# One opening for a two-part kernel, and identity transposes at the end of each recurrent step

## The chip, the cores and the metric

The kernel runs on one core of a Trainium2 chip. The metric is device time in microseconds (us) for one execution. Engines are named TensorE (PE in the profile, its weight loads PEld), VectorE (DVE), ScalarE (ACT), GpSimd (POOL) and SyncE (SP, which here issues all DMAs). They run side by side and meet only at semaphores. PEclk in the profile is the share of full speed that TensorE was granted; in this trace it is 0.50 (1.2 GHz) or 1.00 (2.4 GHz) at any moment, and a figure between is a mean over a stretch.

## The reference

`x` has 8 sequences of 1024 rows of 512 values, `adj` is a 1024 x 1024 matrix that serves twice: as first weight matrix of the recurrence and as mask of the second part. Part one is a recurrence over the 1024 rows, with all 8 sequences side by side:

```python
h = relu(layernorm(x))
def step(memory, token):
    h = gelu(concat([token, memory]) @ adj.T + b1)
    proposed = h @ W2.T + b2
    g = sigmoid(proposed)
    return memory * (1 - g) + proposed * g
x = x + all_memories
```

Part two is a causal attention without softmax, for each sequence by itself:

```python
h = relu(layernorm(x))
z_l, z_g, v = h @ W_lang.T, h @ W_grav.T, h @ W_V.T
A_l = relu(cosine(z_l, z_l)) * off_diagonal
A_g = exp(-|z_g_i - z_g_j|^2 / (2 sigma^2)) * off_diagonal
K = w * rownorm(A_l * adj) + (1 - w) * rownorm(A_g * adj)
x = x + (K @ v) @ W_O.T
```

## The kernel before

All matrix products are made in 16-bit pieces: a weight is split into a high and a low f16 part, a value of the memory or hidden layer into three bf16 parts, so that the result is near f32.

**First opening** (lines 127 to 213, then 267 to 500). A block of its own loads `adj` and `W2`. VectorE takes the largest absolute value of each (lines 182, 185), GpSimd reduces over partitions (155), four small VectorE operations turn that into powers of two, and then 24 *jobs* follow: TensorE transposes four 128 x 128 tiles into one of eight PSUM banks (169), VectorE writes the high part (211) and the low part (213). A barrier ends the block. The next block loads token rows, normalises them (`layer_norm`, 474), transposes them (`give_tokens`, 570), splits them (328 on ScalarE, 480 on VectorE) and multiplies the first chunk's tokens with the token half of the first weight matrix: 96 matmuls of 512 columns (675), taken out by VectorE (496). The second chunk's tokens are normalised and turned behind that.

**The loop** (`step` on TensorE, 629; `step` on VectorE, 502; ScalarE, 338 to 368). 16 chunks of 64 steps, unrolled in pairs of chunks. One step on TensorE, in this order: the first layer, 64 matmuls of 24 columns against `w1m` (565), which wait for the new memory (642, 645); `fill(t, 0)`, three matmuls of 128 columns for the next chunk's token products (584); the second layer, 64 matmuls against `w2t`, which wait for the hidden layer in four groups; `fill(t, 1)`, three more; then `turned(0)` and `turned(1)`. VectorE sums the parts, splits the hidden layer, forms the new memory with a scan (380) and its two rests (398, 404); ScalarE applies Gelu and Tanh.

`turned` (634) does something in 16 of the 64 steps only: for tokens of a coming chunk (steps 21, 25, 29, 37 and the one after each) it turns two 128 x 128 tiles of normalised rows per step (`turn_tokens`, 599); for results (steps 1, 18, 34, 50 and the one after each) two tiles of the history (`turn_rows`, 611). In the other 48 steps TensorE goes from the fill to the wait for the next memory. VectorE has added work in some steps (layer norm pieces from step 4 on, token splits three steps behind a turn, output rows two steps behind).

**Second opening** (789 to 1008). After a barrier SyncE loads `W_lang`, `W_grav`, `W_V`, `W_O` into buffers that later hold rows, then `adj` again and two scalars. VectorE takes maxima (927), TensorE transposes twelve groups (1164), VectorE splits eight of them (945, 947), copies four (954), TensorE multiplies W_V and W_O in f32 (1171), VectorE takes the maximum of that (956) and splits it. Only then are the first sequence's rows normalised (975, 989), turned (1181) and multiplied (1151).

**Second part**: a loop over the 8 sequences. SyncE loads the next sequence's rows by one DMA of 2 MB (810).

The lines around the change, in TensorE's step:

```python
pe.wait_ge(fill_done, done + (1 + START))
fill(t, 1, tok[1 - a])
turned(0)
turned(1)
```

Of the kernel before, what the change touches and what calls it, by code (L numbers as in the profile page):

```python
# [6 lines left out]
F32 = mybir.dt.float32  # L7
F16 = mybir.dt.float16
BF16 = mybir.dt.bfloat16
I32 = mybir.dt.int32  # L10
# [50 lines left out]
def build(nc, x, adj, b1, W2, b2, W_lang, W_grav, W_V, W_O, gate_logit, log_sigma, out):  # L61
    ctx = ExitStack()
    with ctx:
# [12 lines left out]
        ones = sb(ctx, "ones", [P, P])  # L76

# [46 lines left out]
        dve_link = sem("dve_link")  # L124


        with ExitStack() as tmp:
            adj_sb = sb(tmp, "adj_sb", [P, KH, H])
            w2_sb = sb(tmp, "w2_sb", [P, KD, H])
            wmax = sb(tmp, "wmax", [P, 2])  # L130

            jobs = ([("w1t", k, m) for k in range(KD) for m in (0, 4)]
                    + [("w1m", k, m) for k in range(KD) for m in (0, 4)]
                    + [("w2", k, 0) for k in range(KH)])
            block = tmp.enter_context(nc.Block())

            @block.sync
            def _(sp):
                sp.dma_start(adj_sb[:, :, :], adj.rearrange("(m p) k -> p m k", p=P)).then_inc(adj_in, 16)
                sp.dma_start(w2_sb[:, :, :], W2.rearrange("(m p) k -> p m k", p=P)).then_inc(w2_in, 16)  # L140
                with nc.allow_non_contiguous_dma(reason="1536 words, once"):
                    sp.dma_start(b1c[:, :], b1.rearrange("(m p) -> p m", p=P)).then_inc(bias_in, 16)
                    sp.dma_start(b2c[:, :], b2.rearrange("(m p) -> p m", p=P)).then_inc(bias_in, 16)

            @block.gpsimd
            def _(pool):
                pool.memset(ident[:, :], 0.0).then_inc(const_set, 1)
                pool.memset(ones[:, :], 1.0).then_inc(const_set, 1)
                pool.wait_ge(const_set, 2)
                pool.affine_select(ident[:, :], ident[:, :], [[-1, P]], ALU.not_equal, 1.0, base=0,  # L150
                                   channel_multiplier=1).then_inc(const_ready, 1)
                pool.affine_select(off_diag[:, :], ones[:, :], [[-1, P]], ALU.not_equal, 0.0, base=0,
                                   channel_multiplier=1).then_inc(const_ready, 1)
                pool.wait_ge(wmax_ready, 2)
                pool.partition_all_reduce(TWO_W, wmax[:, :], P, bass.bass_isa.ReduceOp.absmax).then_inc(wmax_all, 1)

            @block.tensor
            def _(pe):
                pe.wait_ge(const_ready, 2)
                pe.wait_ge(adj_in, 16)  # L160
                for n, (what, k, m) in enumerate(jobs):
                    if what == "w2" and k == 0:
                        pe.wait_ge(w2_in, 16)
                    if n >= 8:
                        pe.wait_ge(wt_done, n - 7)
                    for i in range(4):
                        src = w2_sb[:, i, k * P:(k + 1) * P] if what == "w2" else \
                            adj_sb[:, m + i, (k + KD * (what == "w1m")) * P:(k + 1 + KD * (what == "w1m")) * P]
                        last = nc.tensor.transpose(bank[n % 8][:, i * P:(i + 1) * P], src, ident[:, :])
                    last.then_inc(wt_ps_ready, 1)  # L170

            @block.vector
            def _(dve):
                n_link = [0]

                def link(ins):
                    n_link[0] += 1
                    ins.then_inc(dve_link, 1)
                    dve.wait_ge(dve_link, n_link[0])

                dve.wait_ge(adj_in, 16)
                nc.vector.tensor_reduce(wmax[:, 0:1], adj_sb[:, :, :], AX.XY, ALU.max,
                                        apply_absolute_value=True).then_inc(wmax_ready, 1)
                dve.wait_ge(w2_in, 16)
                nc.vector.tensor_reduce(wmax[:, 1:2], w2_sb[:, :, :], AX.XY, ALU.max,
                                        apply_absolute_value=True).then_inc(wmax_ready, 1)
                dve.wait_ge(wmax_all, 1)

                e = TWO_W.bitcast(I32)
                s = scl[:, 2:4].bitcast(I32)  # L190
                inv = scl[:, 4:6]
                link(nc.vector.tensor_single_scalar(e, e, EXP_MASK, ALU.bitwise_and))
                link(nc.vector.tensor_scalar(e, e, float(87 << 23), None, ALU.max))
                link(nc.vector.tensor_scalar(s, e, -1.0, float(268 << 23), ALU.mult, ALU.add))
                link(nc.vector.tensor_scalar(inv.bitcast(I32), e, float(-(14 << 23)), None, ALU.add))
                link(nc.vector.tensor_tensor(INV_S12, INV_S12, INV_S2, ALU.mult))
                link(nc.vector.tensor_scalar(HALF_INV_S2, INV_S2, 0.5, None, ALU.mult))
# [1120 lines left out]
```

## Time and profile before

| What | Value |
|---|---|
| median of 3 runs | 6519.73 us (6515.88 to 6520.6) |
| the profiled execution's own time | 6517.29 us |
| its span, first to last instruction | 6515.6 us |
| mean granted TensorE clock | 0.751 |
| busy: TensorE, weight loads, VectorE | 5920.8 us, 4845.5 us, 4797.1 us |
| busy: ScalarE, GpSimd | 2574.9 us, 232.7 us |
| instructions | 347077 |

Busy time is the union of an engine's instructions. A matmul's end is modelled and overlaps the next one's start, so a TensorE that is busy 91% of the span can still have slack; the clock strip and the idle time before a group, with what ended it, say more. Windows are given in us from the start of the span.

### The profile page before, as it was taken

To read this page: it belongs to the slowest core of one execution; us is meant where nothing else is said; L and a number is where in the kernel's file an instruction comes from. 1 tells how busy PE (TensorE), PEld (TensorE's weight loads), DVE (VectorE), ACT (ScalarE), POOL (GpSimd) and SP (SyncE) were. 2 spreads that over 40 slices of the span, in tenths; PEclk is the share of its full clock that TensorE was granted. 3 is DMA by queue.
4 is the path that set the end of the run, shared out by engine and by line. 5 is a ranking of instruction groups with operands and counts; after the bars stand their busy time and mean duration, and the time that the engine had idled before them with its cause. 6 is when DMAs were issued, how large, how long until landed. Compare 5 with 4: busy or idle time off the path is not lost. (4 is left out here: it accounts for less than half of the span.)

```text
span 6515.6 us, 347077 instructions
## 1 busy us (share of the span) xinstructions
PE 5920.8 (91%) x146092; PEld 4845.5 (74%) x146092; DVE 4797.1 (74%) x26672; ACT 2574.9 (40%) x11278; POOL 232.7 (4%) x1036
## 2 busy tenths in 40 slices
PE   5999999999999999999999899999996999999999
PEld 4888888888888888888888888888883555555555
DVE  6777777777877777777778777777774675555667
ACT  1444444444444444444444444444442333333333
POOL 0000000000000000000000000000000000000000
PEclk6667676666767676767667666767667999999999
DMA  2000000000000000000000000000001111101011
GB/s 69 11 17 11 17 20 11 17 11 17 14 17 11 17 11 17 20 11 17 11 17 11 21 11 17 11 17 14 17 11 70 40 35 35 33 33 37 27 40 36
DMA packets 65446, 143.27 MB, mean 22 GB/s; under 512 B 7440, under 2 KB 7440, under 8 KB 63888
## 3 DMA queue, kind: packets, MB, share of 16 engines
q1 hardware_dynamic: 63888, 120.88, 5.9%
q8 instruction: 1175, 19.25, 1.2%
q14 instruction: 383, 3.14, 0.2%
HBM read 87.04 MB, written 33.82 MB: 19 GB/s over the span
## 5 line engine op out<-in xcount | busy, mean ns | idle before, releaser
L565 PEld LDWEIGHTS psum<-mem,w1m_hi 128*128 128x128 f16 x32768 | 1781.0, 101 | 623.4 <-DVE mem L404 597.4
L565 PE MATMUL psum<-mem,w1m_hi 128*128 128x24 bf16 x32768 | 1888.8, 179 | 374.3 <-DVE mem L404 349.0
L565 PEld LDWEIGHTS psum<-hid,w2t_hi 128*128 128x128 f16 x32768 | 1808.0, 102 | 165.5 <-DVE hid L514 91.5
L565 PE MATMUL psum<-hid,w2t_hi 128*128 128x24 bf16 x32768 | 1913.5, 180 | 17.9 <-DVE hid L514 5.0
L565 PE MATMUL psum<-hid,w2t_lo 128*128 128x24 bf16 x32768 | 1894.6, 179 | 0.8 <-issue 0.5
L565 PE MATMUL psum<-mem,w1m_lo 128*128 128x24 bf16 x32768 | 1870.2, 178 | 0.0
L565 PEld LDWEIGHTS psum<-hid,w2t_lo 128*128 128x128 f16 x32768 | 1822.1, 102 | 1.1 <-issue 1.1
L565 PEld LDWEIGHTS psum<-mem,w1m_lo 128*128 128x128 f16 x32768 | 1797.1, 101 | 0.0
L344 ACT ACTIVATE hid<-pre_sum 128x16 f32<-128x16 f32 x4096 | 868.1, 216 | 1156.0 <-DVE pre_sum L507 1155.9
L514 DVE TENSOR_TENSOR hid<-hid 128x16 f32<-128x16 f32 x8192 | 1086.8, 170 | 149.7 <-DVE hid L514 11.0
L507 DVE TENSOR_REDUCE pre_sum<-psum 128x16 f32<-128x64 f32 x4096 | 879.0, 223 | 403.6 <-PE psum L565 403.6
L364 ACT ACTIVATE factors<-prod 128x16 f32<-128x16 f32 x2048 | 442.5, 216 | 905.4 <-DVE prod L373 905.4
L367 ACT ACTIVATE mem<-new 128x16 f32<-128x16 f32 x2048 | 457.4, 223 | 665.1 <-DVE new L380 665.1
L373 DVE TENSOR_REDUCE prod<-psum 128x16 f32<-128x64 f32 x2048 | 430.4, 210 | 327.0 <-PE psum L565 325.8
L380 DVE TENSOR_TENSOR_SCAN new<-factors,addends 128x48 f32<-128x48 f32 x2048 | 527.1, 257 | 65.7 <-ACT factors L364 2.1
L584 PE MATMUL psum<-tok_lo,w1t_hi 128*128 128x128 f16 x2056 | 570.9, 278 | 0.0
L584 PE MATMUL psum<-tok_hi,w1t_lo 128*128 128x128 f16 x2056 | 569.0, 277 | 0.0
L584 PE MATMUL psum<-tok_hi,w1t_hi 128*128 128x128 f16 x2056 | 511.2, 249 | 1.0 <-DVE pre L496 1.0
L387 DVE TENSOR_TENSOR addends<-prod,new 128x32 f32<-128x32 f32 x2048 | 394.8, 193 | 35.1
L398 DVE TENSOR_TENSOR mem<-new 128x16 f32<-128x16 f32 x2048 | 369.1, 180 | 35.5
L312 POOL COPY hist<-new 128x32 f32 x1024 | 228.7, 223 | 4611.6 <-DVE addends L543 4611.6
L404 DVE TENSOR_TENSOR mem<-mem 128x16 f32<-128x16 f32 x2048 | 351.4, 172 | 35.4
(212 smaller groups left out, 6968.8 us busy)
## 6 DMA issues: line engine op xcount, KB each, us to landing
xa<-in_x SPq DMA_DIRECT2D x72, 256.0 KB, 4.1
rows_l<-x SPq DMA_DIRECT2D x9, 2048.0 KB, 9.8
xc<-in_x SPq DMA_DIRECT2D x68, 256.0 KB, 3.4
x<-xo SPq DMA_DIRECT2D x65, 256.0 KB, 2.9
xr<-x SPq DMA_DIRECT2D x64, 256.0 KB, 2.7
out<-o SPq DMA_DIRECT2D x64, 256.0 KB, 2.0
adj_sb<-in_adj SPq DMA_DIRECT2D x1, 4096.0 KB, 13.5
adj_m<-in_adj SPq DMA_DIRECT2D x1, 4096.0 KB, 22.2
```

The source lines that it names most:

```text
L344: nc.scalar.activation(hid[:, GT * g:GT * g + GT, 0, :], pre_sum[:, GT * g:GT * g + GT, :], ACT.Gelu, scale=inv_s12).then_inc(gelu_ready[g ...
L364: nc.scalar.activation(factors[:, 2 * h:2 * h + 2, :, 1], prod[:, 2 * h:2 * h + 2, :], ACT.Tanh, scale=half_inv_s2).then_inc(operands_read ...
L367: nc.scalar.activation(mem[:, 2 * h:2 * h + 2, 0, :], new[:, 2 * h:2 * h + 2, :, NEW], ACT.Copy).then_inc(mem_ready[h], 1)
L373: nc.vector.tensor_reduce(prod[:, 2 * h:2 * h + 2, :], p_ps[h].rearrange("p m s b -> p m b s"), AX.X, ALU.add).then_inc(psum_read[h], 1)
L380: nc.vector.tensor_tensor_scan(flat(new, k), flat(factors, k), flat(addends, k), 0.0, ALU.mult, ALU.add).then_inc(mem_new[h], 1)
L387: nc.vector.tensor_tensor(addends[:, k, :, 0:2], prod[:, k, :].unsqueeze(3).to_broadcast([P, 2, B, 2]), new[:, k, :, NEW].unsqueeze(3).to_ ...
L398: nc.vector.tensor_tensor(mem[:, k, 1, :], new[:, k, :, NEW], new_hi[:, k, :], ALU.subtract).then_inc(mem_r1[h], 1)
L404: nc.vector.tensor_tensor(mem[:, k, 2, :], mem[:, k, 1, :], mem_hi[:, k, 1, :], ALU.subtract).then_inc(mem_ready[h], 1)
L507: nc.vector.tensor_reduce(pre_sum[:, GT * g:GT * g + GT, :], y_ps[g].rearrange("p m s b -> p m b s"), AX.X, ALU.add).then_inc(ysum_ready[g ...
L514: nc.vector.tensor_tensor(hid[:, k, i + 1, :], hid[:, k, i, :], hid_hi[:, k, i, :], ALU.subtract).then_inc((hid_r1, hid_ready)[i][g], 1)
L565: last = nc.tensor.matmul(banks[m // per][:, at:at + W], w[i][:, k, m * P:(m + 1) * P], parts[:, k, :, :], start=first and m % per == 0 an ...
L584: last = nc.tensor.matmul(bank[6][:, half * FW + at:half * FW + at + FW // 2], w1t[w][:, k, m * P:(m + 1) * P], x[i][:, k, half * FW + at: ...
```

## The change

**One opening.** The first block with its barrier goes; its work moves into the loop's block. Token rows are loaded and normalised ahead of `adj`. The 24 weight jobs become 40 (36 transposed groups and four for the product of `W_V` and `W_O`), with a ring of four PSUM banks instead of eight; ScalarE now writes each high part and VectorE the low part. 8 jobs run ahead of the first chunk's token matmuls, 16 between them (two behind each group of 12 matmuls), and the second part's weights follow the second chunk's tokens; the buffers of `hist`, `xo` and `xc` hold those weights until the loop needs them. ScalarE instead of VectorE takes out the first chunk's products.

```diff
+                for m in range(KH):
+                    act.wait_ge(pre_ps_ready, m + 1)
+                    nc.scalar.activation(pre[:, 0, m, :], bank[2 + m % 4], ACT.Identity, bias=b1c[:, m:m + 1],
+                                         scale=s2).then_inc(pre_ready, 1)
+                    high_part(TOKEN_JOBS + 2 * m)
+                    high_part(TOKEN_JOBS + 2 * m + 1)
...
+                def low_part(n):
+
+                    (hi, lo), scale = job_parts(n)
+                    dve.wait_ge(wt_hi_done, n + 1 if n < VO else n - KD + 1)
+                    nc.vector.scalar_tensor_tensor(lo, job_bank(n), scale, hi, ALU.mult, ALU.subtract).then_inc(wt_done, 1)
...
+                def job(n):
+
+                    what, k, m = jobs[n]
+                    if n >= 4:
+                        pe.wait_ge(wt_done, n - 3)
...
+                        last = nc.tensor.transpose(job_bank(n)[:, i * P:(i + 1) * P], src, ident[:, :])
+                    last.then_inc(wt_ps_ready, 1)
```

**Transposes.** 24 transposes of the identity stand ahead of the loop, and each step that turns nothing gets two, into columns 256 to 383 of two banks of the first layer's output, which nothing reads:

```diff
+                def occupy(piece):
+
+                    unread = y_bank[NG - 2 + piece][:, 2 * P:3 * P]
+                    nc.tensor.transpose(unread, ident[:, :], ident[:, :])
+
                 def step(pair, a, t):
...
                     def turned(piece):
                         for at, k in TOK_AT.items():
                             if t in (at, at + 1):
-                                turn_tokens(pair * 2 + (a + 2), k, 2 * (t - at) + piece)
+                                return turn_tokens(pair * 2 + (a + 2), k, 2 * (t - at) + piece)
                         for e, at in enumerate(ROWS_AT):
                             if t in (at, at + 1):
-                                turn_rows(pair * 2 + a, e, 2 * (t - at) + piece)
+                                return turn_rows(pair * 2 + a, e, 2 * (t - at) + piece)
+                        occupy(piece)
...
+                pe.wait_ge(bias_slot, KD)
+                for n in range(24):
+                    nc.tensor.transpose(p_bank[1][:, 2 * P:3 * P], ident[:, :], ident[:, :])
                 pe.wait_ge(slots_written, 1)
```

**SyncE's queue** in the first part: four token loads, `adj`, `W2`, the two biases, a wait for the first normalised chunk, four more token loads, the four weights of the second part, and, once the last weight product is made, the residual rows:

```diff
+                for n, w in enumerate((W_lang, W_grav, W_V, W_O)):
+                    sp.dma_start(raw[n], w.rearrange("(m p) k -> p m k", p=P)).then_inc(raw_in, 16)
+                sp.wait_ge(wt_done, VO)
+                sp.wait_ge(vo_ps, KD)
                 for j in range(JT):
                     sp.dma_start(xc[:, j, :], rows(x, 0, j)).then_inc(xc_in[j], 16)
```

**Second part.** Its weight work is gone. The rows of each sequence come by eight DMAs with a semaphore each, first of all in the queue for the first sequence, and the row statistics wait for one row at a time. The row normalisation and turning of the first sequence stand ahead of the off-diagonal product and the small constants on VectorE, and ahead of the two gate exponentials on ScalarE.

```diff
-                            sp.dma_start(rows_l[:, :, :], seq[bass.ds(nxt, 1), :, :, :]).then_inc(xl_in, 16)
+                            for j in range(NT):
+                                sp.dma_start(rows_l[:, j, :], seq[bass.ds(nxt, 1), :, j, :]).then_inc(xl_in[j], 16)
```

## Rows read from the trace of the kernel before

**Rows 1.** The page's strip of forty equal slices: granted TensorE clock, in tenths.

```profile
PEclk6667676666767676767667666767667999999999
```

**Rows 2.** Windows by stage: span, busy us (count) by engine, PEclk, DMA share, GB/s.

```profile
0.00:122.21 122.21, 54.48 (x249) 34.09 (x249) 76.13 (x139) 6.49 (x11) 3.27 (x10) 0.71 0.26 86
122.21:4907.00 4784.79, 4393.19 (x137728) 3995.98 (x137728) 3722.64 (x24126) 2058.32 (x10304) 228.49 (x1023) 0.68 0.05 15
...
4913.13:4999.16 86.03, 32.62 (x112) 21.29 (x112) 46.14 (x106) 5.34 (x10) 0.76 (x2) 0.63 0.35 128
4999.16:6515.55 1516.39, 1439.40 (x8000) 793.45 (x8000) 951.15 (x2299) 504.67 (x954) 0.00 (x0) 0.99 0.10 34
```

**Rows 3.** Windows of single steps, seventh chunk, first matmul to first matmul.

```profile
1922.80:1927.46 4.66, 4.66 (x137) 4.24 (x137) 3.49 (x24) 1.99 (x10) 0.22 (x1) 0.50 0.02 5
1927.46:1932.08 4.62, 4.31 (x137) 3.90 (x137) 3.47 (x24) 1.99 (x10) 0.22 (x1) 0.84 0.02 4
1932.08:1937.00 4.92, 4.03 (x134) 3.69 (x135) 4.10 (x25) 1.97 (x10) 0.23 (x1) 1.00 0.02 5
...
2025.99:2030.56 4.57, 4.03 (x135) 3.69 (x135) 3.45 (x24) 2.45 (x11) 0.22 (x1) 1.00 0.01 4
...
2160.12:2164.94 4.82, 4.03 (x135) 3.69 (x135) 4.11 (x25) 1.97 (x10) 0.23 (x1) 0.95 0.02 3
...
2206.66:2211.31 4.65, 4.32 (x135) 3.94 (x135) 3.48 (x24) 1.99 (x10) 0.22 (x1) 0.50 0.02 4
```

**Rows 4.** Timeline of TensorE, two step ends: start, us, instruction, [idle before].

```profile
2002.10 0.31 PE L584 MATMUL psum<-tok_hi,w1t_lo 128*128 128x128 f16 x1
2002.75 0.20 PE L565 MATMUL psum<-mem,w1m_hi 128*128 128x24 bf16 x1 [0.33 <-DVE mem L404]
...
2006.86 0.63 PE L611 MATMUL psum<-ident,hist 128*128 128x128 f32 x2
2007.40 0.19 PE L565 MATMUL psum<-mem,w1m_hi 128*128 128x24 bf16 x1
```

**Rows 5.** Timeline of the first opening.

```profile
72.31 2.47 DVE L445 BATCH_NORM_STATS2 stats<-xa 128x6 f32<-128x512 f32 x4 [5.33 <-DMA xa<-in_x]
...
80.17 3.67 PE L575 MATMUL psum<-ident,xn 128*128 128x128 f32 x16 [25.22 <-DVE xn L463]
...
85.26 0.61 PE L675 MATMUL psum<-tok_hi,w1t_hi 128*128 128x512 f16 x1 [1.42 <-DVE tok_lo L480]
...
86.51 0.63 PE L675 MATMUL psum<-tok_hi,w1t_hi 128*128 128x512 f16 x1
...
108.10 0.81 DVE L496 TENSOR_SCALAR pre<-psum,scl,b1c 128x512 f32<-128x512 f32 x1 [1.78 <-PE psum L675]
```

**Rows 6.** Groups by line, first opening: count | busy us, mean ns | idle before.

```profile
L182 DVE TENSOR_REDUCE wmax<-adj_sb 128x1 f32<-128x8192 f32 x1 | 8.7, 8687 | 14.3 <-DMA adj_sb<-in_adj 14.3
...
L213 DVE SCALAR_TENSOR_TENSOR w1t_lo<-psum,scl,w1t_hi 128x512 f16<-128x512 f32 x8 | 6.0, 750 | 0.3
...
L328 ACT ACTIVATE tok_hi<-psum 128x512 f16<-128x512 f32 x8 | 4.8, 597 | 48.7 <-PE psum L575 48.6
```

**Rows 7.** Groups by line, second opening.

```profile
L1171 PE MATMUL psum<-v_hi,rows_g 128*128 128x512 f32 x32 | 16.1, 666 | 7.1 <-DVE v_hi L954 7.1
...
L927 DVE TENSOR_REDUCE g_wmax<-rows_l 128x1 f32<-128x2048 f32 x2 | 4.5, 2280 | 17.4 <-DMA rows_g<-in_L_gnn_W_O 17.4
...
L954 DVE COPY v_hi<-psum 128x512 f32<-128x512 f32 x4 | 2.5, 680 | 0.0
L956 DVE TENSOR_REDUCE g_wmax<-psum 128x1 f32<-128x2048 f32 x1 | 2.3, 2292 | 16.2 <-PE psum L1171 16.2
```

**Rows 8.** Timeline of VectorE in the second opening.

```profile
4982.64 4.84 DVE L975 BATCH_NORM_STATS2 g_stats<-rows_l 128x6 f32<-128x512 f32 x8
```

**Rows 9.** The page's DMA issues: count, KB each, median us from issue to landing.

```profile
xa<-in_x SPq DMA_DIRECT2D x72, 256.0 KB, 4.1
rows_l<-x SPq DMA_DIRECT2D x9, 2048.0 KB, 9.8
```

More of the change, by code:

```diff
@@ L216, in build @@
+        scale_set, raw_in, vo_ps = sem("scale_set"), sem("raw_in"), sem("vo_ps")
+        preset = sem("preset")
         with ExitStack() as tmp:
@@ L499, in _ @@
+                link(nc.vector.tensor_tensor(S12, S1, S2, ALU.mult))
+                dve.wait_ge(bias_in, 32)
+                link(nc.vector.tensor_scalar(b1c[:, :], b1c[:, :], S12, None, ALU.mult))
+                dve.sem_inc(scale_set, 1)
+                pieces = norm_pieces(1)
+                for n in range(TOKEN_JOBS, JOBS):
+                    low_part(n)
+                    if n - TOKEN_JOBS < len(pieces):
+                        pieces[n - TOKEN_JOBS]()
                 for k in range(KD):
@@ new lines, in _ @@
+                for n in range(LATE, VO):
+                    dve.wait_ge(wt_ps_ready, n + 1)
+                    nc.vector.tensor_copy(woT[:, n - LATE, :], job_bank(n)).then_inc(wt_done, 1)
+                for k in range(KD):
+                    dve.wait_ge(wt_done, VO)
+                    nc.vector.tensor_scalar(p_ps[k // 2][:, k % 2, PARTS, :],
+                                            ones[:, 0:B], b2c[:, k:k + 1], S2, ALU.mult,
+                                            ALU.mult).then_inc(bias_slot, 1)
@@ L502, in step @@
+                dve.wait_ge(vo_ps, KD)
+                largest(4, wmax_g[:, 2:3], psum[:, 2:6, :])
+                scales_begin(3)
+                powers(wmax_all_g[:, 2:3], sc[:, 2:3], isc[:, 2:3])
+                dve.sem_inc(scale_set, 1)
+                for n in range(VO, VO + KD):
+                    low_part(n)
                 def step(now, between):
@@ L678, in _ @@
                     last.then_inc(pre_ps_ready, 1)
-                pe.wait_ge(bias_slot, KD)
+                    if m == 4:
+                        pe.wait_ge(w2_in, 16)
+                    job(TOKEN_JOBS + 2 * m)
+                    job(TOKEN_JOBS + 2 * m + 1)
                 pe.wait_ge(pre_ready, KH)
+                give_tokens(1)
+                pe.wait_ge(raw_in, 64)
+                for n in range(JOBS, VO):
+                    job(n)
+                pe.wait_ge(wt_done, VO)
+                pe.wait_ge(tok_ready, 2 * KD)
+                for m in range(KD):
+                    for k in range(KD):
+                        last = nc.tensor.matmul(bank[2 + m][:, :], raw[2][:, k, m * P:(m + 1) * P], woT[:, k, :],
+                                                start=k == 0, stop=k == KD - 1)
+                    last.then_inc(vo_ps, 1)
                 for t in range(CH - FK, CH):
```

371 lines of the change are left out of this document (164 added, 207 removed).

## The prediction

> **What bounds the kernel now.** I read the page's strip of forty slices first. Its PEclk line [rows 1] stands at 6 or 7 tenths for thirty slices and at 9 for the last ten: TensorE gets its full clock in the second part and not in the first. The windows by stage [rows 2] put lengths to that. An opening of 122.2 us; the recurrent loop, 4784.8 us at a granted clock of 0.68; a second opening of 86.0 us between the two parts, in which TensorE works 32.6 us; and 1516.4 us of the second part at 0.99. The last needs nothing.
>
> The loop has 16 chunks of 64 steps, so a step takes 4784.8 / 1024 = 4.67 us. It is one chain: a step's first matmul waits for VectorE to hand over the memory of the step before. Two numbers matter inside it.
>
> First, what the clock is worth. The windows of single steps [rows 3] have a step at clock 0.50 (1.2 GHz) of 4.65 us (2206.66) and one at 1.00 (2.4 GHz) of 4.57 us (2025.99), neither with other work in it. That is 0.08 us per step for half of the clock, 0.16 us for each 1.00.
>
> Second, what raises it. Step 1 of the chunk (1922.80) runs at 0.50 and ends with two transposes of 128x128; step 2 (1927.46) runs at 0.84 and does the same; step 3 (1932.08) runs at 1.00. Sixteen steps of each chunk end with such a pair (lines 599 and 611). The sixteen steps that come right behind one, the first at 1927.46 and the last at 2160.12 (0.95) in this chunk, have a mean of 0.93; most others lie between 0.50 and 0.80.
>
> The timeline of two step ends [rows 4] shows why the pair is free even at the lower clock. In a step without it TensorE's last fill matmul starts at 2002.10 and lasts 0.31; then the engine sits idle for 0.33 us, until VectorE's second rest (line 404) lets the next step start at 2002.75. In the next step the pair starts at 2006.86 and is over at 2007.49, its last part already beside the following step, which starts at 2007.40: 4.65 us from 2002.75, as in a step without.
>
> **The change part by part.** *The pair of identity transposes per step.* It goes into the 64 - 16 = 48 steps of each chunk that turn nothing, 768 in all, at the same place and in the same shape as the pair of [rows 4]. Its own cost is taken as nothing: it lies in the 0.33 us before the wait on line 404, and the turned step at 1922.80 (4.66) is within 0.01 of the plain one at 2206.66. The bounds: without that cover, each pair pushes the next step by its two starts, at the lower clock 0.23 us each (sixteen in 3.67 us at 80.17 [rows 5]), so 0.46 us a step; below nothing it can't go but by the clock. TensorE has nothing queued behind it that waits for anything earlier than the new memory, and no other engine waits for it, since nothing reads what it writes.
>
> Its gain: every step then follows a turned one, so I take the 0.93 of the sixteen as the clock of all. The ends are 0.68 (no change) and 1.00. Some steps stay low, I think, because VectorE's added work (layer norm, outputs) stretches them and TensorE idles longer. (0.93 - 0.68) x 0.16 = 0.040 us, times 1024 = 41 us. The ends: 0 and 0.32 x 0.16 x 1024 = 52 us.
>
> On transposes the Trainium skill ("TensorE: Matmul & The Clock Gate", Part 4: PE-mode transpose) says that the full-rate state does not engage for them, since they do not count as PE work in the same way. By that rule the loop's gain would be 0. The rows behind turned steps [rows 3] speak against it here, so the sum goes by them.
>
> *The first opening.* Before, the chain is: adjacency lands, VectorE splits all 24 weight jobs alone, a barrier, then the tokens and their matmuls. Afterwards the tokens go ahead, ScalarE takes each job's high part and VectorE the low part only, the matmuls of the first chunk run between the jobs, and the second part's weights are made here too. Times of day and durations are from [rows 5 to 7] and [rows 9]; a transpose at full clock I put at 0.135 us, a little over half of the 0.23; the steps:
> - four loads of token rows, issued from 0.8 on and 4.1 us each to land, are in by about 7.4; layer norm, 72.31 to 80.17, 7.9 us: at 15.3.
> - transposes and splits of the first tokens, 80.17 to 85.26: at 20.4. The adjacency, behind them in the queue, is in by then (VectorE's maximum of it could start at 14.3 before, and four loads now stand ahead).
> - absolute maximum of the adjacency 8.7, GpSimd's reduction and four small links 1.4: at 30.5.
> - eight jobs at VectorE's 0.75 with a first high part of 0.60: at 37.1.
> - the first chunk's 96 matmuls, 85.26 to 108.1 = 22.8 us, with sixteen jobs between them on TensorE, four transposes and 0.54 us each, 8.7: at 68.6. VectorE's maximum of W2 (half of the adjacency's size, so 4.4) and its links end at 43.8 and hold only the jobs, whose low parts keep pace (2 x 0.75 and two pieces of layer norm in the 3.7 us of one round).
> - second chunk's tokens, sixteen transposes and the splits behind the last, 3.7: at 72.3.
> - two maxima of 2.28, reduction and links 1.3: at 78.2.
> - eight jobs at 0.75 and one fill of the pipe 0.7: at 85.0; four copies of 0.68: at 87.7.
> - the product of W_V and W_O, 16.1: at 103.8.
> - its maximum 2.3, reduction and links 1.1, four low parts and the first high part 3.6, the bias slots 0.6: at 111.4.
>
> The loop began at 122.2, so the opening gives back 10.8 us although it holds work of the second one. The 24 transposes before the loop (24 x 0.135 to 0.23 = 3 to 6 us on TensorE) stand beside that last maximum and the low parts, 7.6 us; uncovered they would cost their 6. The end that speaks against me is TensorE at 1.2 GHz through the whole middle: 96 matmuls at the pace of the first ones, three starts from 85.26 to 86.51, 0.42 us each, make 40 instead of 22.8 us, and sixteen jobs 6 more. The other end I put at 5 us less, the waits for GpSimd and links that I counted whole.
>
> SyncE's queue: the loads of the token rows for the residual wait for the last weight product, at 104 instead of 83; the first use is after step 1 of the loop, near 120, and they land in 4 us.
>
> *The second opening.* All weight work goes. What stays [rows 8]: the eight token rows, now eight loads; the first statistics when the first lands, 4913.2 + 4.1 = 4917.3; eight of them 4.84: 4922.1 (the last load, issued some 4 us after the first, lands before the eighth); from the end of the statistics (4987.48) to the first matmul (4999.16) as before 11.7: 4933.8. That is 65.4 us earlier than 4999.16. If the eight together are as slow as the one load of 2 MB (9.8 us [rows 9]) it is 63.8. The adjacency and the gate values now land behind the rows, near 4934: ScalarE's wait for the gates is behind its eight activations, and VectorE needs the adjacency only 20 us into the batch, so I cost this at nothing; if ScalarE had to wait, a few us.
>
> *The row loads inside the second part.* Eight issues instead of one, near 0.5 us each, in a stretch where 20 us lie between issue and use: nothing, and up to 8 batches x 1 us.
>
> Sum: 41 + 10.8 + 65.4 = 117.2 us. The profiled execution took 6517.29 (span 6515.6 and 1.7 around it), so 6400.1; it lies 2.4 below the median 6519.73, and on the median the forecast is 6402.5 us. Its own range is 6385 to 6420.
>
> **The rivals.**
> A. *The clock stays.* Identity turns, or turns in every step, do not hold it: loop as before, 6402.5 + 41 = 6443.5. For it: the turned data in [rows 3] are real, here one operand is the identity turned into itself, and no step of before follows more than two turned ones. Against it: the same instruction in the same shape, and 1.00 behind two of them. The rule of the Trainium skill ("TensorE: Matmul & The Clock Gate", Part 4) would give this time too.
> B. *The pair is not covered, and the kernel gets slower.* TensorE takes its work in order, so a pair that is late stands in front of the next step's first matmul. If VectorE's last rest came earlier by the 0.33 us, the pair would cost its 0.46 us x 768 = 353 us against 76 from the two openings: 6519.7 - 76 + 353 = 6797. It decides from 76 / 768 = 0.10 us uncovered per step, with no gain of the clock. For it: the pair just fits at 1.2 GHz. Against it: 4.66 beside 4.65 [rows 3, 4], and at 2.4 GHz the pair is shorter.
> C. *The merged opening is slow.* TensorE stays at 1.2 GHz between its waits there: 18 + 6 and 2 of waiting, 26 us more: 6428.5. For it: the strip of matmuls begins low at 85.26, and the jobs now break it up. Against it: from 85.26 to 108.10 is 22.8 us, which most of the 96 can only have made at the upper level [rows 5], and the jobs are TensorE work too.
>
> **How the numbers follow.** Forecast 0.70, A 0.15, C 0.11, B 0.04. The range runs from 6384, the forecast with a clock of 1.00 and a few us more from the opening, to 6448, which takes in C and A; outside are B and some 4 in 100 on the fast side. A measurement of this kernel can tell about 0.2%, 13 us. All cases but B lie more than 70 us below 6519.7; B is slower unless only a part is uncovered: faster 0.96, same 0.01, slower 0.03.
>
> **What would show it.** In the changed profile: PEclk 9 in the loop's slices and a mean near 0.93 in the loop's window; a plain step near 4.58 us; no step longer because of the pair, that is the next step's first matmul still released by line 404's work; loop begun near 111; first matmul of the second part some 21 us behind its barrier instead of 86. Wrong I am if the loop's mean step stays at 4.67 or grows, or if the opening ends later than 122.

## The result and the profile after

The changed kernel takes 6409.23 us (median of four executions, 6406.56 to 6414.97), the kernel before, run beside it, 6520.16 us: a ratio of 0.9832, 95% interval 0.9815 to 0.9849. That is 110.9 us less, where 117.2 were forecast; the time of 6402.5 was 6.7 us too low, inside the range. The profiled execution took 6414.97 us (span 6413.2) and is the slowest of its four, so the parts below, read from it, add up to 102.3 us and not to 110.9.

The page's strip of the granted clock after the change, beside [rows 1]:

```profile
PEclk9988899889989998999899899989888999999999
```

Windows by stage after (columns as in [rows 2]): opening, loop, second opening, second part.

```profile
0.00:108.37 108.37, 65.31 (x353) 44.60 (x353) 70.48 (x138) 33.32 (x55) 4.35 (x13) 0.91 0.41 131
108.37:4871.20 4762.83, 4455.66 (x139264) 4026.79 (x139264) 3713.28 (x24125) 2048.29 (x10303) 228.30 (x1023) 0.90 0.06 15
...
4877.50:4899.00 21.50, 5.78 (x32) 5.75 (x32) 15.71 (x45) 3.61 (x7) 0.00 (x0) 0.52 0.89 318
4899.00:6413.20 1514.20, 1438.23 (x8002) 792.86 (x8000) 955.07 (x2321) 506.53 (x957) 0.00 (x0) 0.99 0.10 34
```

Against [rows 2], the loop's clock goes from 0.68 to 0.90, and the second opening from 86.0 to 21.5 us. From first to last step start the loop takes 4758.2 instead of 4779.8 us. The difference of the two spans is made up thus:

| Stage | before | after | gain | forecast |
|---|---|---|---|---|
| start to first step | 122.2 | 108.4 | 13.8 | 10.8 |
| first to last step start | 4779.8 | 4758.2 | 21.5 | 41 |
| last step start to first matmul of the second part | 97.2 | 32.5 | 64.6 | 65.4 |
| the rest | 1516.4 | 1514.1 | 2.3 | 0 |

The last row's 2.3 us are not shown to come from the change: the second part took 1510.3 to 1516.9 us in every profile of this document but one (experiment 3).

The step ends look as the prediction wanted them. Timeline of TensorE after, a plain step's end (columns as in [rows 4]):

```profile
1927.77 0.22 PE L638 MATMUL psum<-tok_hi,w1t_lo 128*128 128x128 f16 x1
1927.82 0.39 PE L686 MATMUL psum<-ident 128*128 128x128 f32 x2
1928.54 0.19 PE L619 MATMUL psum<-mem,w1m_hi 128*128 128x24 bf16 x1 [0.33 <-DVE mem L393]
```

The pair (line 686) ends at 1928.21, and TensorE still idles 0.33 us until VectorE's second rest (now line 393) releases the step. At the full clock the pair takes 0.39 us and has that much room left.

Windows of single steps after, in the seventh chunk (columns as in [rows 3]): steps 3, 4, 20, 21, 53 and 62.

```profile
1909.64:1914.61 4.97, 4.32 (x137) 3.91 (x137) 4.13 (x25) 1.99 (x10) 0.22 (x1) 0.84 0.02 3
1914.61:1919.31 4.70, 4.37 (x136) 4.02 (x137) 4.01 (x25) 1.99 (x10) 0.22 (x1) 0.64 0.41 115
...
1989.04:1993.86 4.82, 4.25 (x136) 3.84 (x137) 4.11 (x25) 1.97 (x10) 0.22 (x1) 1.00 0.01 3
1993.86:1998.46 4.60, 4.57 (x137) 4.10 (x137) 3.46 (x24) 1.96 (x10) 0.22 (x1) 0.80 0.45 119
...
2141.14:2145.71 4.57, 4.26 (x137) 3.85 (x137) 3.45 (x24) 1.96 (x10) 0.22 (x1) 1.00 0.86 233
...
2182.86:2187.43 4.57, 4.25 (x137) 3.85 (x137) 3.45 (x24) 1.97 (x10) 0.22 (x1) 1.00 0.01 4
```

Step 62 had 0.50 and 4.65 us in [rows 3] and has 1.00 and 4.57 now. Steps 3 and 20 are stretched by VectorE (4.13 and 4.11 us busy instead of 3.45), and the clock is down in the step behind each, at 0.64 and 0.80, although that step follows a pair. Over all 16 chunks step 4 has a mean clock of 0.66, step 21 of 0.70, step 37 of 0.73, step 53 of 0.82.

The opening after, timeline (first statistics, the second four weight jobs, first token matmuls, product of W_V and W_O, first step):

```profile
9.14 2.47 DVE L434 BATCH_NORM_STATS2 stats<-xa 128x6 f32<-128x512 f32 x4 [7.29 <-DMA xa<-in_x]
...
33.45 3.67 PE L740 MATMUL psum<-ident,adj_sb 128*128 128x128 f32 x16 [11.12 <-DVE w1t_lo L484]
...
38.78 0.38 PE L755 MATMUL psum<-tok_hi,w1t_hi 128*128 128x512 f16 x1 [1.66 <-DVE w1t_lo L484]
38.99 0.38 PE L755 MATMUL psum<-tok_lo,w1t_hi 128*128 128x512 f16 x1
...
86.80 14.00 PE L773 MATMUL psum<-adj_sb,xc 128*128 128x512 f32 x32 [1.02 <-DVE adj_sb L542]
...
108.37 0.18 PE L619 MATMUL psum<-mem,w1m_hi 128*128 128x24 bf16 x1 [3.60 <-ACT psum L326]
```

The token matmuls start 0.21 us apart from the first on, where [rows 5] begin at 0.42: the full clock is there through the whole middle. Transposes alone brought it: TensorE idled 11.12 us ahead of 33.45, the granted clock was 0.50 from 31 to 37 us, and from 38 on it was 1.00, while the engine had done nothing but the sixteen transposes of the line at 33.45.

The second opening after, timeline:

```profile
4877.30 3.99 SPq L880 DMA_DIRECT2D rows_l<-x  x8
...
4880.10 0.69 DVE L993 BATCH_NORM_STATS2 g_stats<-rows_l 128x6 f32<-128x512 f32 x1 [6.22 <-DMA rows_l<-x]
4881.59 0.69 DVE L993 BATCH_NORM_STATS2 g_stats<-rows_l 128x6 f32<-128x512 f32 x1 [0.79 <-DMA rows_l<-x]
...
4885.43 2.01 DVE L993 BATCH_NORM_STATS2 g_stats<-rows_l 128x6 f32<-128x512 f32 x3 [0.31 <-DMA rows_l<-x]
...
4899.16 0.39 PE L1191 MATMUL psum<-wT_grav_hi,hT_hi 128*128 128x512 f16 x1
```

The first row is in 2.8 us after its load is issued; after that the statistics wait for one row at a time (4880.10 to 4887.4) instead of running in one piece of 4.84 us [rows 8].

One line of the trace was in no step of the prediction. Every 128th step TensorE jumps back to the head of the unrolled loop. Timeline of TensorE, the first matmul behind the first jump, before and then after:

```profile
721.14 0.20 PE L565 MATMUL psum<-mem,w1m_hi 128*128 128x24 bf16 x1 [3.45 <-issue]
```

```profile
703.86 0.20 PE L619 MATMUL psum<-mem,w1m_hi 128*128 128x24 bf16 x1 [4.10 <-issue]
```

"issue" means that TensorE waited for no other engine: its own jump, for this first one 3.76 us in the sequencer's record before and 4.70 after, held it. The seven steps over a jump take 7.43 us on average before and 8.56 after, so the changed loop loses 7 x 1.12 = 7.9 us there.

### The profile page after: what moved, and what is told of

Its sections match the earlier page's. It is cut to its first block and busy times, and to the rows that moved or that the text cites. A ratio compares the mean times of both kernels' runs of the same rounds, so it can differ in the third digit from the quotient of the medians.

```text
span 6413.2 us, 350373 instructions
## 1 busy us (share of the span) xinstructions
PE 5965.6 (93%) x147652; PEld 4870.4 (76%) x147652; DVE 4755.9 (74%) x26632; ACT 2592.0 (40%) x11322; POOL 232.9 (4%) x1037
## 5 line engine op out<-in xcount | busy, mean ns | idle before, releaser
L619 PEld LDWEIGHTS psum<-mem,w1m_hi 128*128 128x128 f16 x32768 | 1745.5, 97 | 538.4 <-DVE mem L393 502.0
L619 PE MATMUL psum<-mem,w1m_hi 128*128 128x24 bf16 x32768 | 1860.8, 176 | 279.9 <-DVE mem L393 243.6
L619 PEld LDWEIGHTS psum<-hid,w2t_hi 128*128 128x128 f16 x32768 | 1766.5, 97 | 198.1 <-DVE hid L568 176.0
L619 PE MATMUL psum<-hid,w2t_hi 128*128 128x24 bf16 x32768 | 1879.5, 175 | 29.0 <-DVE hid L568 5.8
L619 PE MATMUL psum<-hid,w2t_lo 128*128 128x24 bf16 x32768 | 1864.4, 174 | 0.9 <-issue 0.9
L619 PEld LDWEIGHTS psum<-hid,w2t_lo 128*128 128x128 f16 x32768 | 1786.7, 97 | 1.1 <-issue 1.1
L619 PEld LDWEIGHTS psum<-mem,w1m_lo 128*128 128x128 f16 x32768 | 1765.2, 98 | 1.0 <-issue 1.0
L638 PE MATMUL psum<-tok_lo,w1t_hi 128*128 128x128 f16 x2056 | 486.5, 237 | 0.0
L638 PE MATMUL psum<-tok_hi,w1t_lo 128*128 128x128 f16 x2056 | 484.1, 236 | 0.0
L638 PE MATMUL psum<-tok_hi,w1t_hi 128*128 128x128 f16 x2056 | 467.0, 227 | 0.0
```

The source lines that it names most:

```text
L619: last = nc.tensor.matmul(banks[m // per][:, at:at + W], w[i][:, k, m * P:(m + 1) * P], parts[:, k, :, :], start=first and m % per == 0 an ...
L638: last = nc.tensor.matmul(bank[6][:, half * FW + at:half * FW + at + FW // 2], w1t[w][:, k, m * P:(m + 1) * P], x[i][:, k, half * FW + at: ...
```

## The experiments

The kernel before took 6516.67, 6512.47 and 6518.94 us beside experiments 1 to 4, 5 to 8 and 9 to 12. So each is told as a difference to the before of its own comparison: the changed kernel has -110.9 by that measure. The executions of one kernel are spread over 3 to 17 us, the intervals of the ratios are some 9 to 11 us to either side, and a difference of some 5 us between two experiments isn't told from none by the times alone. "Loop" is first to last step start of the profiled execution.

**1. The change without the pairs.** In `turned`:

```diff
-                        occupy(piece)
```

> The changed kernel without the pair of identity transposes per step (the 24 ahead of the loop stay). If the pair raises the clock and costs nothing, the loop falls back to a granted clock near 0.68 and a mean step near 4.67 us, and the time rises by the 22 to 30 us that the loop gained: 6431 to 6440 us. The seven steps in which the unrolled loop jumps back fall from 8.56 to about 7.4 us if the pair's instructions lengthen TensorE's jump. Rival, that the clock in the loop comes from the 24 transposes or the merged opening: clock stays near 0.90 and the time within 5 us of 6409.

Measured: 6444.48 us, ratio 0.9891 [0.9876, 0.9907], -72.2 us. Window of its loop:

```profile
107.13:4886.65 4779.52, 4388.05 (x137595) 3991.55 (x137595) 3722.59 (x24102) 2056.80 (x10293) 229.78 (x1022) 0.68 0.06 15
```

The loop is that of before, in clock and time (4779.5 and 0.68), and the openings bring their part without it. By the medians the pairs are worth 110.9 - 72.2 = 38.7 us, by the loops of the profiled executions 21.3. The profiled execution of this kernel, 6437.44, is the fastest of its four, that of the changed kernel the slowest.

**2. The pairs alone**, in the kernel before:

```diff
-                                turn_tokens(pair * 2 + (a + 2), k, 2 * (t - at) + piece)
+                                return turn_tokens(pair * 2 + (a + 2), k, 2 * (t - at) + piece)
...
+                        occupy(piece)
```

> The kernel before with the pair of identity transposes per step and nothing else of the change. If the three parts of the change add up independently: first matmul of the loop at 122.2 us as before, second opening 86 us as before, loop clock near 0.90 and a mean step near 4.65, so 6520 - 22 to 28 = 6492 to 6498 us. Rival, that the loop's gain needs the new opening: 6520. Jumps back near 8.5 us instead of 7.4.

Measured: 6488.72 us, 0.9957 [0.9943, 0.9970], -28.0 us. Window of its loop:

```profile
119.86:4875.38 4755.52, 4439.92 (x139129) 4013.15 (x139129) 3708.93 (x24102) 2046.73 (x10293) 227.99 (x1022) 0.92 0.05 15
```

The clock rises to 0.92 and the loop falls by 24.3 us; both openings stay as before (119.9 and 86.0). So the clock comes from the pairs alone, and they are worth about two thirds of the 41 us. Taken singly, the two parts of the change add up to 72.2 + 28.0 = 100.2 us, together they bring 110.9; with intervals of some 10 us on each, that doesn't show that they depend on one another.

**3. Other instructions in the same place.** Each transpose becomes two f16 matmuls of 128 columns:

```diff
-                    nc.tensor.transpose(unread, ident[:, :], ident[:, :])
+                    for i in range(2):
+                        nc.tensor.matmul(unread, w1t[0][:, i, 0:P], w1t[0][:, i + 2, 0:P], start=True, stop=True,
+                                         skip_group_check=True)
```

> The changed kernel with each identity transpose replaced by two ordinary f16 matmuls of 128 columns on weights, into the same unread columns. Theory: the clock follows TensorE's work, whatever its kind, so clock 0.90 and 6405 to 6415 us. Rival, that transposes count for less than ordinary matmuls: the clock rises to 0.95 or more and the time falls by some 6 us below the changed kernel. Rival the other way, that identity transposes are special: clock under 0.85, time up by 5 to 25 us.

Measured: 6407.45 us, 0.9831 [0.9818, 0.9845], -109.2 us. Window of its loop:

```profile
107.58:4857.72 4750.14, 4449.18 (x140663) 4084.00 (x140663) 3709.27 (x24102) 2049.12 (x10293) 229.71 (x1022) 0.90 0.06 15
```

The clock is the same 0.90. Identity transposes hold it as well as ordinary matmuls do.

**4. More turns in the stretched steps**: two more turns in twelve steps that VectorE stretches.

```diff
                     turned(0)
                     turned(1)
+                    if t in (3, 10, 14, 20, 24, 28, 32, 36, 40, 50, 52, 54):
+                        occupy(0)
+                        occupy(1)
```

> The changed kernel with two further identity transposes in the twelve steps of a chunk that are stretched by other engines' work (steps 3, 10, 14, 20, 24, 28, 32, 36, 40, 50, 52, 54). Theory: the clock falls behind stretched steps, because TensorE idles longer in them; with more to do there it holds: clock of the steps behind them from 0.66 to 0.80 up to over 0.9, loop clock near 0.95, time 5 to 8 us below the changed kernel. Rival, that the clock falls there for another reason or that two more don't fit: same time or up to 10 us more.

Measured: 6406.79 us, 0.9830 [0.9817, 0.9844], -109.9 us. The clock of the loop rises to 0.94, and the time doesn't follow. Timeline of TensorE at the end of step 14:

```profile
1966.29 1.06 PE L686 MATMUL psum<-ident 128*128 128x128 f32 x4
1967.15 0.23 PE L619 MATMUL psum<-mem,w1m_hi 128*128 128x24 bf16 x1
```

and of VectorE:

```profile
1966.65 0.17 DVE L393 TENSOR_TENSOR mem<-mem 128x16 f32<-128x16 f32 x1
```

The memory is ready at 1966.82. In the changed kernel the first matmul follows VectorE's rest by 57 ns (the median; the steps over a jump left out); here four turns at the lower clock stand in front of it until 1967.15, with no idle time before it. All such losses together are 10.5 us, nearly all of them in seven of the twelve steps (10, 14, 24, 28, 40, 50, 54), which lose 160 to 340 ns whenever it happens (60 once), and that eats what the clock gives. This is the mechanism of rival B, in steps where twice the work was put.

**5. Without the 24 transposes ahead of the loop:**

```diff
-                for n in range(24):
-                    nc.tensor.transpose(p_bank[1][:, 2 * P:3 * P], ident[:, :], ident[:, :])
```

> The changed kernel without the 24 identity transposes ahead of the loop; the pair per step stays. Theory: they stand beside VectorE's and ScalarE's last weight parts and cost nothing, and without them only the first one or two steps run at the lower clock: loop begins within 1 us of 108.4, first steps 0.1 us longer, loop clock 0.90. The same edit moves the loop's instructions to another place in TensorE's program: if the jump back of 8.56 us hangs on that place and not on the number of instructions (two kernels with more of them had 7.4), it may fall to 7.4 here, which is worth 8 us; if it hangs on the pair, it stays at 8.2 to 8.7. Total 6400 to 6412 us.

Measured: 6415.89 us, 0.9850 [0.9837, 0.9864], -96.6 us: 14 us lost. The opening (107.4) and the first steps are as in the changed kernel. The loss is at every jump back. Timeline of TensorE, first jump, first and second matmul behind it:

```profile
701.19 0.20 PE L619 MATMUL psum<-mem,w1m_hi 128*128 128x24 bf16 x1 [3.15 <-issue]
704.51 0.20 PE L619 MATMUL psum<-mem,w1m_lo 128*128 128x24 bf16 x1 [2.65 <-issue]
```

The jump itself is shorter (7.45 us for the step), but TensorE stalls again, 2.65 us, in front of its second matmul, and the step behind the jump takes 7.39 instead of 4.63 us. Over seven jumps the two steps together are 11.5 us longer than in the changed kernel.

**6. More turns in four stretched steps only**, those behind which experiment 4 had gained (3, 20, 36 and 52; otherwise as there).

> The changed kernel with two further identity transposes in four steps of a chunk only (3, 20, 36, 52: those that an output row of VectorE stretches by 0.25 to 0.35 us). Theory: the steps behind them (4, 21, 37, 53), at a clock of 0.66 to 0.82 now, rise to over 0.9 and shorten by 8 to 40 ns; none of the losses of the twelve-step version (steps 10, 14, 24, 28, 50, 54); 1.5 to 2.5 us in all, so 6399 to 6407 us with the jumps back at 7.4 and 8 us more with them at 8.5. Rival: the longer turns in the four steps take back what the steps behind them gain: no change.

Measured: 6399.26 us, 0.9826 [0.9813, 0.9839], -113.2 us. Windows of steps 4 and 21:

```profile
1909.06:1913.70 4.64, 4.61 (x136) 4.06 (x136) 3.98 (x25) 1.96 (x10) 0.22 (x1) 0.85 0.40 117
1988.28:1992.85 4.57, 4.25 (x137) 3.85 (x137) 3.45 (x24) 1.96 (x10) 0.22 (x1) 1.00 0.44 120
```

Over all chunks, step 4 goes from 0.66 to 0.88, step 21 from 0.70 to 0.95, 37 from 0.73 to 0.95, 53 from 0.82 to 0.99. The transfers that fall into steps 4 and 21 stayed (DMA share 0.40 and 0.44 here, 0.41 and 0.45 in the changed kernel). So the dips behind stretched steps come from the idle time in them. The gain, 2.3 us against the changed kernel, is within the spread.

**7. One turn instead of two in each plain step:**

```diff
-                        occupy(piece)
+                        if piece == 0:
+                            occupy(piece)
```

> The changed kernel with one identity transpose per plain step instead of two. If the clock follows how much of TensorE's idle time is filled, it lies between 0.68 and 0.90, about 0.78, and the time lies 12 to 16 us above the changed kernel. Rival, that what counts is whether TensorE does anything between the fill and the next step: 0.90 and no change.

Measured: 6424.42 us, 0.9866 [0.9851, 0.9881], -88.1 us; clock of the loop 0.73, loop 4770.4. The expectation had the clock at 0.78 and a loss of 12 to 16 us; the loss is 22.8. The second turn brings 0.18 of the 0.22 in the clock.

**8. The second part's rows by one DMA of 2 MB again:**

```diff
-                for j in range(NT):
-                    sp.dma_start(rows_l[:, j, :], seq[0][:, j, :]).then_inc(xl_in[j], 16)
+                sp.dma_start(rows_l[:, :, :], seq[0]).then_inc(xl_in[0], 16)
...
```

The same is done to the loads inside the loop over the sequences, and VectorE's statistics wait for the whole.

> The changed kernel with each sequence's rows loaded by one DMA of 2 MB again, as before the change, and the statistics waiting for all of it. Theory: in the opening of the second part the statistics can begin 9.8 us after the issue instead of 2.8, and eight of them then take 4.8: first matmul 26 us behind the barrier instead of 21.9, 4 us more; inside the batches nothing changes, since the load has 20 us: second part 1514 us as now. Rival: eight issues hold up SyncE's other transfers in each batch, so that one DMA makes the second part shorter by several us and the total falls.

Measured: 6409.02 us, 0.9842 [0.9829, 0.9856], -103.5 us. From the last step's start to the first matmul of the second part it takes 37.8 instead of 32.5 us, so the eight loads are worth 5.3 there; nothing moves in the later sequences (second part 1511.8, against 1514.1). Its loop, with the same instructions in the same places as the changed kernel's, took 4748.7 us at a clock of 0.92: 31.1 less than before, where the profiled execution of the changed kernel had 21.5. That spread is between executions.

**The jump back.** Experiments 1 to 8 left the jump with steps of 7.4 in some kernels and 8.2 to 8.7 in others, in no order of work or count. The next four move the start or the end of the loop in TensorE's instruction stream with hardly a change of TensorE's work in time. The f16 form has two instructions more per turn than the transpose, so four more in a step that has a pair, and eight more per pass of the loop for each step so written, as a pass is two chunks long.

**9. Experiment 6 with ten plain steps in the f16 form** (41 to 49 and 57):

```diff
+                    if t in (41, 42, 43, 44, 45, 46, 47, 48, 49, 57):
+                        for i in range(2):
+                            nc.tensor.matmul(unread, w1t[0][:, i, 0:P], w1t[0][:, i + 2, 0:P], start=True, stop=True,
+                                             skip_group_check=True)
+                    else:
+                        nc.tensor.transpose(unread, ident[:, :], ident[:, :])
...
```

> The kernel with two more turns in steps 3, 20, 36 and 52, and in ten plain steps (41 to 49 and 57) each identity transpose written as two f16 matmuls of 128 columns: 80 instructions more on TensorE per pass of the loop, 496 over the kernel without pairs (240 beyond a multiple of 256). Theory A (the price of the loop's jump back goes by where its ends lie in TensorE's instruction stream, in pieces of 256): the step over the jump falls from 8.19 us to near 7.4, seven times 0.8 = 5 us less than the kernel with the four steps alone, about 107 to 119 us below before instead of 113, nearest 118. Theory B (the price goes with the number of instructions): the step over the jump stays at 8.2 or grows, and the time is that of the four steps alone, 113 below before. Both: clock near 0.93, other steps as before.

Measured: 6402.74 us, 0.9819 [0.9806, 0.9833], -116.2 us. The step over the jump falls from 8.19 to 7.25 us, as theory A has it. Timeline of TensorE, first jump:

```profile
701.81 0.20 PE L619 MATMUL psum<-mem,w1m_hi 128*128 128x24 bf16 x1 [2.83 <-issue]
```

In time it is 3 us better than experiment 6, where theory A said 5; the times don't tell it from that one, nor from the changed kernel. Its loop doesn't show the gain at all: 4749.6 us, where experiment 6 has 4747.0, though the seven steps over a jump are 6.5 us shorter together. The other steps are 9 ns longer on average; steps 54 and 55 alone take back 3.8 us. It has the lowest ratio of all.

**10. The changed kernel with 16 plain steps in the f16 form**, otherwise as in 9 (5 to 9, 12, 13, 16, 17, 42 to 48).

> The changed kernel with the f16 form in 16 plain steps: 128 instructions more per pass (512 over the kernel without pairs, a multiple of 256). Theory A (placement): the step over the jump is near 7.4 us instead of 8.56, the time some 8 us below the changed kernel, about 118 below before. Theory B (count): 8.5 to 9.1, time as the changed kernel, 110 below before.

Measured: 6407.83 us, 0.9829 [0.9816, 0.9843], -111.1 us. The step over the jump is 7.45 us, as theory A says, and the loop 4749.7, 8.5 us shorter than in the profiled execution of the changed kernel. The 8 us that it also expected of the time are not there: -111.1 against -110.9. A stall in the second part, told at the end, may have taken some of them.

**11. The f16 form in all plain steps but those 16** (condition of 10 with `not in`).

> The f16 form in all plain steps but 16: 640 instructions over the kernel without pairs (128 beyond a multiple of 256). Theory A (placement): the step over the jump is 8.2 to 8.7 us, as in the changed kernel, 5 to 8 us in time above the all-f16 kernel that had 7.44. Theory B (count; fewer than the all-f16 kernel): 7.4 or less, time as the all-f16 kernel, 109 below before.

Measured: 6415.12 us, 0.9839 [0.9826, 0.9853], -103.8 us, 5.4 above experiment 3. The step over the jump is 8.44 us, with fewer instructions in the loop than experiment 3 has (7.44). Timeline of TensorE, first jump:

```profile
704.34 0.20 PE L619 MATMUL psum<-mem,w1m_hi 128*128 128x24 bf16 x1 [4.44 <-issue]
```

Theory A holds, the count (B) doesn't.

**12. Experiment 10 without the 24 transposes.**

> As the mix of 16 f16 steps, without the 24 transposes ahead of the loop, so that the loop's start and end lie 48 instructions earlier. Theory A1 (the start of the loop decides on a second stall behind the jump): the step behind the jump takes 7.4 us as in the kernel without the 24 turns, the time 14 to 20 us above the mix with them. Theory A2 (start and end together, as the body is now a multiple of 256): the jump 7.4, the step behind it 4.62, time equal to the mix with the 24 turns within 3 us.

Measured: 6422.23 us, 0.9848 [0.9835, 0.9862], -96.7 us, 14.4 above experiment 10. Timeline of TensorE, first jump:

```profile
702.56 0.20 PE L619 MATMUL psum<-mem,w1m_hi 128*128 128x24 bf16 x1 [3.06 <-issue]
705.86 0.20 PE L619 MATMUL psum<-mem,w1m_lo 128*128 128x24 bf16 x1 [2.62 <-issue]
```

The second stall of experiment 5 is back, with the end of the loop elsewhere (step behind the jump 7.33 us). So the place of the loop's start decides on it (theory A1).

## Why the prediction came out as it did

*As a whole.* The mechanism held in all three parts, the sizes did not: of the three terms the loop's is the one that was far off. The range took in rivals A and C as well, so a time inside it says less than the clock and experiments 1 to 3 do. That the median is only 6.7 us off, where the parts of the profiled execution miss by 14.9 (102.3 against 117.2), is in part luck: the first opening gave 3.0 us more than forecast and the rest 2.3, and the profiled execution is the slowest of its four.

*The pair costs nothing: held.* The next step's first matmul follows VectorE's rest by 57 ns (the median) in plain and turned steps, before and after; the pair lies in the idle time of [rows 4].

*The loop's gain: right mechanism, too large.* 41 us were forecast as (0.93 - 0.68) x 0.16 x 1024. The pairs bring 28.0 (experiment 2) and 38.7 us (after against experiment 1) by medians, 21 to 31 by the loops of profiled executions. Three terms were off:
- The clock is 0.90 to 0.92, not 0.93. The sixteen steps that gave the 0.93 did not include steps 4, 21, 37 and 53, which stay lowest; experiment 6 shows that it is the idle time in the stretched step ahead of each. The prediction expected that some steps stay low, for this reason, but put no number on it. In the changed kernel 0.028 x 0.16 x 1024 = 4.6 us are missing.
- The price of the clock. 0.16 us per 1.00 came from two single steps of 4.57 and 4.65 us. They are not quite alike: the one at full clock holds an eleventh ScalarE instruction (x11 beside x10 in [rows 3]), though plain steps after the change have 4.57 too. Without the steps over a jump, the mean step goes from 4653.3 to 4624.4 ns for 0.22 of clock in the changed kernel, 0.13 per 1.00; in experiment 2 it is 0.12, in experiment 8 0.16. In the profiled execution that is (0.16 - 0.13) x 0.22 x 1024 = 6.8 us. The 16 places of a chunk whose steps were longest before (above 4.65 us, the step behind the jump left out) gain 14 ns in the changed kernel, the other 47 gain 33. That VectorE's added work and not TensorE's clock sets the length of the long ones fits this, but no run separated it.
- The jump back, 7.9 us more, which the prediction did not have. By experiments 9 to 12 it is a matter of place: the 384 instructions that the pairs add per pass put the loop's end where the jump is dear.

Together 4.6 + 6.8 + 7.9 = 19.3 us, the miss of the profiled execution (41 - 21.5 = 19.5). How much of the difference between executions (21.5 in one loop, 31.1 in its like) belongs to the second term, no run shows.

*The first opening: 13.8 instead of 10.8 us.* The product of W_V and W_O took 14.00 us, not the 16.1 that [rows 7] gave, as the clock was full: 2.1 of the 3 us. The first stages were later by up to 1.8 us (normalised at 17.1, not 15.3, as the rows land at 9.1), the middle earlier by 1.0, at 67.6.

*The second opening: 64.1 from the barrier (86.0 to 21.9), forecast 65.4.* Two errors nearly cancel: the first row landed after 2.8 us, not 4.1; but the eight statistics took 7.3, paced by the loads, not 4.8. The 11.7 us from there to the first matmul stayed. What the separate loads are worth was put at 1.6 us (65.4 against 63.8) and measured as 5.3 (experiment 8).

*The 24 transposes ahead of the loop*, put at nothing, do work nothing by themselves, but without them the kernel loses 14 us (experiments 5 and 12): they shift the loop's start.

*The rivals.* A (clock stays, 6443.5) fell: 0.68 without the pairs (experiment 1, at 6444.48 us), 0.90 with them, and the same 0.90 with f16 matmuls. So the rule of the Trainium skill ("TensorE: Matmul & The Clock Gate", Part 4: PE-mode transpose), that the full rate does not engage for transposes, is contradicted by this trace: transposes added to a loop of other matmuls keep it here, and in the opening after the change transposes alone bring it (0.50 before 37 us, 1.00 from 38). B fell for the pair, but four turns show it (experiment 4). C fell: token matmuls start 0.21 us apart all through, and the opening's clock is 0.91.

## What to carry to other kernels

Where a chain leaves an engine idle in every step and its clock falls for it, unread work in the gap can hold the clock; measure the gap at the lower clock first, because work that is late stands in front of the chain, and doubling it where the gap is short ate the gain. Take the price of a clock change from the whole loop, not from its plainest steps. And look at the step over the jump back when the instruction count of a loop changes: 128 instructions fewer per pass made it 1.0 us longer in this kernel (experiment 11 against 3), and shifting the loop's start by 48 added 2.7 us to the step behind it and cost 14 us in all (experiments 5 and 12).

## What the runs showed of the hardware

TensorE's jump back costs 2.6 to 4.1 us over a plain step of 4.62, by where the loop's end and start lie. Instructions in the trace, counted against the kernel without pairs (experiment 1): ahead of the loop, and per pass; then the last taken modulo 256, and mean us of the seven steps over a jump and of those behind:

```
kernel                     ahead  per pass  mod 256  over   behind
1  no pairs                    0         0        0  7.36    4.62
3  f16 pairs                   0       768        0  7.44    4.62
10 16 steps f16                0       512        0  7.45    4.65
9  placed                      0       496      240  7.25    4.63
4  twelve stretched            0       480      224  7.39    4.61
7  one turn                    0       192      192  7.51    4.63
6  four stretched              0       416      160  8.19    4.62
   changed kernel              0       384      128  8.56    4.63
8  one DMA for rows            0       384      128  8.68    4.62
11 f16 but 16                  0       640      128  8.44    4.62
5  no 24 ahead               -48       384      128  7.45    7.39
12 16 steps f16, no 24       -48       512        0  7.56    7.33
```

With the same start, the time goes by the count modulo 256 and not by the count: 8.2 to 8.7 us at 128 and 160, 7.3 to 7.5 at 192 to 256. With the start 48 instructions earlier a second stall of 2.7 us comes behind the jump. The kernel before and experiment 2 have other code ahead of the loop and are not in the table; there the same 384 instructions take the step over the jump from 7.43 to 8.16 us.

The Trainium skill ("Runtime: NRT & Kernel Launch", Instruction fetch mechanics) says that instructions are fetched in blocks of 256, in sequence, and that a taken branch to a block that isn't held has to wait for the fetch. By that rule the price goes by the place within 256 instructions, as in the table: 0, 512 and 768 cost nearly the same, and so do 384 and 640. The Trainium skill ("Advanced Engine Details and Errata", Control Flow Timing) puts a compare-and-branch at about 108 ns, far below the 3.76 and 4.70 us that the trace has for the first jump of this loop. That the time is a fetch was not measured by itself: the table shows the place, not the transfer.

The second part's own loop lies behind in the same stream and is moved too. In experiments 1, 3 and 10 the code ahead of it is 0, 768 and 512 instructions longer than in experiment 1, all multiples of 256. In these three TensorE also stalls in the second part, shortly behind the jumps and without waiting for another engine: 10.9, 14.7 and 11.4 us in the profiled executions, at most 0.2 in every other. Timeline of TensorE in experiment 3:

```profile
5080.78 0.38 PE L1193 MATMUL psum<-wT_grav_hi,hT_hi 128*128 128x512 f16 x1 [1.96 <-issue]
```

The second part took 1515.4, 1528.0 and 1516.4 us there, 1510.3 to 1515.5 in the other kernels with one opening. How much of the stalls lengthens it, no run separated; but a place that makes the first loop's jump short need not suit the second.

What stays open: executions of one and the same program differ by up to 17 us, at mean clocks that differ by 0.01; and in steps 54 and 55 single steps take 5.0 to 5.9 us in most kernels, 1 to 4 us per execution, with a cause that no run separated.
